# Cross-attention and routed experts on one core: the query rows turned once, split by chunk, and stacked by way of DRAM in whole rows

## The chip, the cores and the metric

The program runs on one core of a Trainium2 chip. The metric is the device time of one execution in microseconds. A profile is of one execution; a time given as a median is over several.

## What is computed

Two batches of 2048 tokens with 512 values each; a context of 128 keys per batch; 16 heads of 32 dims; six experts, two for each token. Everything is float32.

```python
# attention: keys and values are the context itself
q = layernorm(x).reshape(N, Q, 16, 32); k = v = ctx.reshape(N, 128, 16, 32)
energy = where(mask == 0, -1e20, einsum('nqhd,nkhd->nhqk', q, k))
x = x + einsum('nhqk,nkhd->nqhd', softmax(energy / sqrt(512)), v).reshape(N, Q, 512) @ W_out.T
# experts, with a router that takes the two best of six
h = gelu(einsum('btd,edh->bteh', layernorm(x), w1))
x = x + einsum('bteh,ehd,bte->btd', h, w2, expert_weights)
```

## The kernel before

It has three stages one after the other: the attention (0 to about 265 us of the profile), a middle (output projection, second layer norm, router), and the experts. The change touches the attention alone.

**Tiling.** Tokens are taken in 8 blocks of 512 (four tiles of 128), batches in turn. The 512 values of a row are four chunks of 128, so a chunk has four heads. A *unit* is one block with one chunk; there are 32, and there are as many token tiles.

**Split numbers.** Products with float32 precision are made of two parts: a high part rounded to float32r and a low part, the rest. For the scores, the 96 rows of a head's operand are stacked as high, low, high (32 partitions each) in `qst`, against keys stacked to match in `kss`; two further rows carry the mask, two more the token's maximum, high and low.

**The pipeline.** `attention_loop` runs the same `step(i, s)` on every engine, and in step s a stage with lag L works on unit (or tile) s - L:

```python
        L_LOAD, L_STAT, L_NORM, L_TR = -2, 0, 1, 2
        L_UNIT, L_MAX, L_MT, L_SC, L_PV, L_DIV, L_STORE = 6, 8, 9, 10, 11, 12, 13
        SP_AHEAD = 2
```

STAT: mean and variance of a token tile (VectorE), 1/sqrt (POOL). NORM: `xhi`, the normalised rows rounded (ScalarE), the same unrounded `xn` (VectorE), the rest `xlo` (POOL). TR: TensorE turns the tile, four 128x128 transposes for each of `xhi` and `xlo`; ScalarE copies them out of PSUM as `qth` and `qtl`; SP stores them in DRAM (`qhi_d`, `qlo_d`), where the four tiles of a block come together as rows of 512 tokens in runs of 512 B. UNIT: SP loads a unit's rows into `qst` by three DMAs (L508 to L510) of 256 KB, each into 32 partitions. MAX: token scores (`scores_by_token`, L1395, 16 matmuls to a unit, four to a tile) and their maxima per token and head (L1030, VectorE), split by POOL (`nmhl`). MT: TensorE turns the maxima (L1424), ScalarE copies them (`mhl`, L855), SP's DMA (L492) puts them into the last two rows of `qst`. SC: scores again, key by token, less the maximum (`scores_by_key`, L1403), and the exponentials (L842). PV: sums of the exponentials (L1452) and the weighted values (L1456); 1/sum as exp(-ln) by ScalarE (L883, L886). DIV: one Newton step for 1/sum on VectorE in two instructions (`newton`, L1042 and L1044), and the product `atT` (L1053). STORE: SP writes `atT` to `att_d` (L497).

**The order within a step** is written out by hand for each engine, and every engine takes it strictly in that order. TensorE: scores by key of heads 0 and 1; token scores of tiles 0 and 1; transposes of the maxima; scores by key of heads 2 and 3; TR; token scores of tiles 2 and 3; PV. Token scores have two PSUM banks, so those of tile 2 wait for the maxima of tile 0. VectorE: newton; maxima of tile 0; `atT`; maxima of tile 1; STAT; NORM; maxima of tiles 2 and 3. SP works two steps ahead of the lag in name (`SP_AHEAD`), so that step s of SP goes with step s - 2 of the engines: load of x; DMA of the maxima; store of `att_d`; the three loads of `qst`; the two stores of q. The loads of a unit wait for the stores of q (`q_out`) and for the scores by key that last read the same quarter of `qst` (`sc_ready`).

Of the kernel before, what the change touches and what calls it, by code (L numbers as in the profile page):

```python
# [31 lines left out]
P = 128  # L32
# [7 lines left out]
def xattn_moe(nc, x, ctx_in, mask, w_out, proj_w, anchors, routing_temp, w1, w2, out):  # L40
# [51 lines left out]
    with ctx:  # L92
# [45 lines left out]
        xhi = sb("xhi", [P, 2, emb])  # L138
        xlo = sb("xlo", [P, 2, emb])
        xn = sb("xn", [P, 2, emb])  # L140
        qth = sb("qth", [P, 2, kchunks, P])
        qtl = sb("qtl", [P, 2, kchunks, P])
# [4 lines left out]
        newton = sb("newton", [P, blk])  # L147
# [21 lines left out]
        x2 = sb("x2", [P, 2, 4, emb])  # L169
        woH = sb("woH", [P, kchunks, emb], F32R)  # L170
# [93 lines left out]
        B_TH, B_TL, B_MX, B_SC, B_NUM, B_DEN = 0, 1, 2, 4, 6, 7  # L264
# [26 lines left out]
        xhi_done, xn_done, xlo_done = sem("xhi_done"), sem("xn_done"), sem("xlo_done")  # L291
        th_ready, tl_ready = sem("th_ready"), sem("tl_ready")
        qth_done, qtl_done = sem("qth_done"), sem("qtl_done")
# [64 lines left out]
        L_LOAD, L_STAT, L_NORM, L_TR = -2, 0, 1, 2  # L358
        L_UNIT, L_MAX, L_MT, L_SC, L_PV, L_DIV, L_STORE = 6, 8, 9, 10, 11, 12, 13
# [78 lines left out]
        def _(sp):  # L438
# [42 lines left out]
            def step(i, s):  # L481

                w, n, t = at(i, s, 0)
                if live(w, ntile):
                    after(sp, xhi_done, w - 3)
                    after(sp, xn_done, w - 3)
                    sp.dma_start(xin[:, t, :], x_t[block_of(i, s, 0), t, :, :]).then_inc(x_in[t], 16)
# [12 lines left out]
                if live(u, ntile):  # L500
                    if isinstance(u, int) and u == 0:
                        sp.wait_ge(s_row1, 2)
                    for k in range(4):
                        sp.wait_ge(q_out[k], 32 * (n + 1))
                    apart(sp, s_sync)
                    after(sp, sc_ready, hpg * (u - 3))
                    q3 = qhi_d[n, g, :, :].rearrange("(h r) t -> r h t", r=HD)
# [3 lines left out]
                                 qlo_d[n, g, :, :].rearrange("(h r) t -> r h t", r=HD)).then_inc(q_in[g], 16)  # L511
# [121 lines left out]
        def _(pool):  # L633
# [54 lines left out]
            def step(i, s):  # L688

                w, n, t = at(i, s, L_STAT)  # L690
                if live(w, ntile):
                    pool.wait_ge(mv_done, w + 1)
                    after(pool, xhi_done, w - 3)
# [4 lines left out]
                    pool.wait_ge(rstd_done, 2 * w + 2)  # L698
                    apart(pool, s_pool)
                    nc.gpsimd.tensor_scalar(nmr1[:, t, :], mv1[:, t, 0:1], rstd1[:, t, :], -1.0, ALU.mult, ALU.mult)\  # L700
                      .then_inc(nmr_done, 1)

# [11 lines left out]
                w, n, t = at(i, s, L_NORM)  # L714
                if live(w, ntile):
                    pool.wait_ge(xn_done, w + 1)
                    pool.wait_ge(xhi_done, w + 1)
                    after(pool, tl_ready, w - 1)
                    nc.gpsimd.tensor_tensor(xlo[:, t % 2, :].bitcast(F32R), xn[:, t % 2, :], xhi[:, t % 2, :], ALU.subtract)\
                      .then_inc(xlo_done, 1)  # L720
# [92 lines left out]
        def _(act):  # L813
# [31 lines left out]
            def step(i, s):  # L845
# [5 lines left out]
                if live(m, ntile):  # L851
# [3 lines left out]
                    nc.scalar.activation(mhl[:, mg % 2, :], ps[0:2 * hpg, B_TL, :], ACT.Copy).then_inc(mt_done, 1)  # L855
# [3 lines left out]
                f, fn, ft = at(i, s, L_NORM)  # L859
                if live(f, ntile):  # L860
                    act.wait_ge(nmr_done, f + 1)
                    act.wait_ge(x_in[ft], 16 * (fn + 1))
                    after(act, th_ready, f - 1)
                    after(act, xlo_done, f - 1)
                    nc.scalar.activation(xhi[:, ft % 2, :].bitcast(F32R), xin[:, ft, :], ACT.Identity,
                                         bias=nmr1[:, ft, :], scale=rstd1[:, ft, :]).then_inc(xhi_done, 1)

                w, wn, wt = at(i, s, L_TR)
                if live(w, ntile):
                    _, pn, pt = at(i, s, L_TR + 2)  # L870
                    act.wait_ge(th_ready, w + 1)
                    after(act, q_out[pt], 32 * (pn + 1))
                    nc.scalar.activation(qth[:, wt % 2, :, :], ps[:, B_TH, :].rearrange("p (k t) -> p k t", k=kchunks),
                                         ACT.Copy).then_inc(qth_done, 1)
                    act.wait_ge(tl_ready, w + 1)
                    nc.scalar.activation(qtl[:, wt % 2, :, :], ps[:, B_TL, :].rearrange("p (k t) -> p k t", k=kchunks),
                                         ACT.Copy).then_inc(qtl_done, 1)
# [98 lines left out]
        def _(dve):  # L976
# [57 lines left out]
            def step(i, s):  # L1034
# [30 lines left out]
                if live(f, ntile):  # L1065
                    dve.wait_ge(rstd_done, 2 * f + 2)
                    after(dve, xlo_done, f - 1)
                    nc.vector.tensor_scalar(xn[:, ft % 2, :], xin[:, ft, :], mv1[:, ft, 0:1], rstd1[:, ft, :],
# [283 lines left out]
        def _(pe):  # L1352
# [53 lines left out]
            def step(i, s):  # L1406
# [12 lines left out]
                if live(m, ntile):  # L1419
                    w = at(i, s, L_TR + 1)[0]  # L1420
                    pe.wait_ge(nml_done, m + 1)
                    pe.wait_ge(qtl_done, min(w + 1, ntile) if isinstance(w, int) else w + 1)
                    for t in range(4):
                        last = nc.tensor.transpose(ps[0:2 * hpg, B_TL, t * P:(t + 1) * P], nmhl[:, mg % 2, t, :], ident[:])  # L1424
# [4 lines left out]
                w, n, t = at(i, s, L_TR)  # L1429
                if live(w, ntile):  # L1430
                    pe.wait_ge(xhi_done, w + 1)
                    after(pe, qth_done, w)
                    for c in range(kchunks):
                        last = nc.tensor.transpose(ps[:, B_TH, c * P:(c + 1) * P], xhi[:, t % 2, c * P:(c + 1) * P], ident[:])
                    last.then_inc(th_ready, 1)
                    pe.wait_ge(xlo_done, w + 1)
                    after(pe, qtl_done, w)
                    if live(m, ntile):
                        pe.wait_ge(mt_done, m + 1)
                    for c in range(kchunks):  # L1440
# [165 lines left out]
```

## Time and profile before

| | us |
|---|---|
| median of 3 runs | 819.68 (818.59 to 821.65) |
| the profiled execution | 818.2, span 816.4 |
| PE busy | 635.1 (78% of the span) |
| DVE busy | 500.9 (61%) |
| ACT busy | 355.8 (44%) |
| POOL busy | 340.7 (42%) |

The span is the time from the first to the last instruction; 1.8 us of the execution lie around it. Busy shares are over all three stages. Times within the profile count from the span's start. PE is TensorE, DVE VectorE, ACT ScalarE, POOL GpSimd, SP SyncE, which issues DMAs; SPq is SP's queue. L1395 is line 1395 of the kernel.

### The profile page before, as it was taken

Reading aid. Unit: us, or ns where it says so; the run is one execution under the profiler, and the core shown is the slowest. Engines: PE = TensorE matmul, PEld = TensorE weight load, DVE = VectorE, ACT = ScalarE, POOL = GpSimd, SP = SyncE. Lnnn points to the kernel's source line nnn. Section 1 sums busy time; section 2 is a strip of 40 time slices with the busy share of each in tenths; the row PEclk is TensorE's granted clock in tenths of the full one; section 3 lists DMA queues with packets and bytes.
Section 4 is the critical chain, followed back from the end, with each engine's and each line's share of the span. In section 5 each row is a group of like instructions: output and inputs, shape, how many; then the busy total and the mean of one; then the engine's idle time right before and its main releaser. Section 6 shows DMA issues by size and latency. Waiting matters only on the chain.

```text
span 816.4 us, 15640 instructions
## 1 busy us (share of the span) xinstructions
PE 635.1 (78%) x4084; PEld 501.7 (61%) x4085; DVE 500.9 (61%) x1035; ACT 355.8 (44%) x675; POOL 340.7 (42%) x468
## 2 busy tenths in 40 slices
PE   2679999999997888836747645899999999999200
PEld 2566666666552666624636544799999988888100
DVE  7458888888766548526347523555555567667465
ACT  4758877777667165405224221233333333333000
POOL 6643444444100245704707356222222445544474
PEclk9999999999999899967959567999999999999755
DMA  5899999998764698999998825666566688888787
GB/s 181 234 275 264 273 270 272 269 270 235 222 176 151 213 369 294 90 103 285 161 157 125 75 52 79 142 194 193 193 180 194 193 280 264 290 280 264 238 278 246
DMA packets 125333, 173.97 MB, mean 213 GB/s; under 512 B 23382, under 2 KB 59350, under 8 KB 125276
## 3 DMA queue, kind: packets, MB, share of 16 engines
q1 hardware_dynamic: 112188, 137.07, 62.0%
q0 software_dynamic: 13088, 36.22, 16.6%
q8 instruction: 26, 0.43, 0.3%
q14 instruction: 31, 0.25, 0.1%
HBM read 102.83 MB, written 69.88 MB: 212 GB/s over the span
## 4 chain that ended last, share of the span: by engine, by line
PE 39%; DMA 21%; DVE 12%; issue 12%; ACT 7%; POOL 5%; SPq 2%; DVEq 1%; POOLq 0%; ACTq 0%
DMA atL<-att_d 8%; PE ps L1452 4%; DMA y_d<-ysb 3%; PE ps L1395 3%; PE ps L1556 3%; PE ps L1557 3%; PE ps L1558 3%; PE ps L1577 3%; PE ps L1579 3%; PE ps L1578 3%; PE ps L1545 3%; DVE nmax L1030 3%; DMA xn_d<-xn 2%; DVE newton L1042 2%; ACT rden L886 2%
## 5 line engine op out<-in xcount | busy, mean ns | idle before, releaser
L732 POOL DMA_INDIRECT xg<-xn_d,pidx x74 | 70.4, 952 | 153.2 <-DMA pidx<-perm_d 123.0
L956 ACT ACTIVATE xgH<-ps 128x512 fp32r<-128x512 f32 x74 | 44.3, 598 | 126.8 <-PE ps L1545 124.8
L1556 PE MATMUL ps<-w1H,xgH 128*128 x296 | 90.4, 305 | 1.8 <-DVE xgL L1298 1.6
L1395 PE MATMUL ps<-kss,qst 98*128 98x256 f32 x512 | 81.9, 295 | 12.0 <-DVE nmax L1030 8.8
L1030 DVE TENSOR_REDUCE nmax<-ps 128x4 f32<-128x512 f32 x128 | 83.6, 675 | 10.7 <-PE ps L1395 10.7
L1558 PE MATMUL ps<-w1L,xgH 128*128 x296 | 83.8, 283 | 0.0
L1557 PE MATMUL ps<-w1H,xgL 128*128 x296 | 83.7, 283 | 0.0
L1395 PEld LDWEIGHTS ps<-kss,qst 98*128 98x128 f32 x512 | 69.4, 190 | 23.2 <-DVE nmax L1030 17.4
L784 POOL DMA_INDIRECT yg<-y_d,sidx x64 | 64.3, 1005 | 40.2 <-issue 18.2
L1298 DVE TENSOR_TENSOR xgL<-ps,xgH 128x512 fp32r<-128x512 f32 x74 | 51.1, 690 | 40.6 <-ACT xgH L956 40.5
L764 POOL DMA_INDIRECT perm_d<-token,place_now x64 | 63.0, 984 | 23.1 <-issue 20.2
L1311 DVE COPY ysb<-ps 128x512 f32<-128x512 f32 x74 | 51.1, 690 | 32.8 <-PE ps L1579 26.9
L842 ACT ACTIVATE prob<-ps 128x512 f32<-128x512 f32 x128 | 68.3, 583 | 5.4 <-PE ps L1403 5.2
L1577 PE MATMUL ps<-w2H,hH 128*128 x148 | 64.7, 437 | 0.4 <-DVE hL L1304 0.4
L1545 PE MATMUL ps<-ident,xg 128*128 128x128 f32 x296 | 46.1, 279 | 23.8 <-DMA xg<-xn_d,pidx 21.2
L1304 DVE TENSOR_TENSOR hL<-ps,hH 128x256 fp32r<-128x256 f32 x74 | 31.3, 423 | 50.0 <-ACT hH L969 50.0
L1472 PE MATMUL ps<-woH,atH 128*128 128x512 f32 x128 | 56.5, 441 | 6.8 <-DVE atL L1157 4.5
L1545 PEld LDWEIGHTS ps<-ident,xg 128*128 128x128 f32 x296 | 36.9, 142 | 35.9 <-DMA xg<-xn_d,pidx 22.1
L1556 PEld LDWEIGHTS ps<-w1H,xgH 128*128 128x128 f32 x296 | 56.8, 192 | 3.3 <-issue 3.3
L963 ACT ACTIVATE gel<-ps 128x256 f32<-128x256 f32 x74 | 28.5, 385 | 69.6 <-PE ps L1558 64.7
L1579 PE MATMUL ps<-w2L,hH 128*128 x148 | 58.5, 396 | 0.0
L1578 PE MATMUL ps<-w2H,hL 128*128 x148 | 57.8, 391 | 0.0
(182 smaller groups left out, 1496.3 us busy)
## 6 DMA issues: line engine op xcount, KB each, us to landing
y_d<-ysb SPq DMA_DIRECT2D x74, 256.0 KB
qst<-qhi_d SPq DMA_DIRECT2D x64, 256.0 KB, 3.7
xin<-in_x SPq DMA_DIRECT2D x32, 256.0 KB, 4.3
qhi_d<-qth SPq DMA_DIRECT2D x32, 256.0 KB, 4.3
qlo_d<-qtl SPq DMA_DIRECT2D x32, 256.0 KB, 4.5
qst<-qlo_d SPq DMA_DIRECT2D x32, 256.0 KB, 4.3
att_d<-atT SPq DMA_DIRECT2D x32, 256.0 KB, 2.1
atL<-att_d SPq DMA_DIRECT2D x16, 512.0 KB, 4.9
```

The costliest lines, as they stand in the source:

```text
L732: nc.gpsimd.indirect_dma_start(xg[:, p, :], None, xn_d[b], bass.IndirectOffsetOnAxis(ap=pidx[:, p, :], axis=0)).then_inc(xg_in[p], 16)
L784: nc.gpsimd.indirect_dma_start(yg[:, k, z, :], None, y_d[b], bass.IndirectOffsetOnAxis(ap=sidx[:, k, z:z + 1], axis=0))\
L842: nc.scalar.activation(prob[:, g % 2, h, :], ps[:, B_SC + h % 2, :], ACT.Exp, scale=scale)\
L1030: nc.vector.tensor_reduce(nmax[:, g % 2, t, :], ps[:, B_MX + t % 2, :].rearrange("p (h k) -> p h k", h=hpg), axis=AX.X, op=ALU.max, negate ...
L1395: last = mm(ps[:, B_MX + t % 2, o:o + 2 * keys], qst[0:R_MAX, g, h, t * P:(t + 1) * P], kss[0:R_MAX, stack, c:c + 2 * keys], start=(h % 2 ...
L1545: last = nc.tensor.transpose(ps[:, B_X + p, c * P:(c + 1) * P], xg[:, r, c * P:(c + 1) * P], ident[:])
L1556: mm(o, xgH[:, p, c, :], w1h[:, cols], start=(c == 0), stop=False)
L1557: mm(o, xgL[:, p, c, :], w1h[:, cols], start=False, stop=False)
L1558: last = mm(o, xgH[:, p, c, :], w1l[:, cols], start=False, stop=(c == kchunks - 1))
L1577: mm(o, hH[:, p, c, :], w2h[:, cols], start=(c == 0), stop=False)
L1578: mm(o, hL[:, p, c, :], w2h[:, cols], start=False, stop=False)
L1579: last = mm(o, hH[:, p, c, :], w2l[:, cols], start=False, stop=(c == halves - 1))
```

## The change

Normalised rows are no longer split before they are turned. VectorE writes `xn` for a whole block (two blocks are kept), with the heads of a chunk interleaved: value d of head h goes to place 4 d + h of the chunk. TR now works on a unit, not on a tile: when the four tiles of a block are there, TensorE turns one chunk of them by four transposes into one bank (512 tokens). ScalarE copies the bank twice, rounded (`qth`) and unrounded (`qt`); POOL subtracts (`qtl`). SP stores each as 128 whole rows of 2 KB. In DRAM, row 4 r + h is dim r of head h, so that the load of a unit finds the four rows of one partition beside each other (8 KB). `xhi`, `xlo` and `nmr1` go. The lags become L_TR = 5 and L_UNIT = 7; SP now has the stores of q behind the loads as before, by unit. Newton's first half writes its product into the bank of the sums in PSUM, and the second half reads it there, so the next unit's sums wait for the second half (`2 * v`) instead of the first (`2 * v - 1`). The banks of TR and of the turned maxima are now separate.

```diff
-        L_LOAD, L_STAT, L_NORM, L_TR = -2, 0, 1, 2
-        L_UNIT, L_MAX, L_MT, L_SC, L_PV, L_DIV, L_STORE = 6, 8, 9, 10, 11, 12, 13
+        L_LOAD, L_STAT, L_NORM, L_TR = -2, 0, 1, 5
+        L_UNIT, L_MAX, L_MT, L_SC, L_PV, L_DIV, L_STORE = 7, 8, 9, 10, 11, 12, 13
...
# SP, step
                 if live(u, ntile):
...
-                    for k in range(4):
-                        sp.wait_ge(q_out[k], 32 * (n + 1))
+                    sp.wait_ge(q_out[g], 32 * (n + 1))
                     apart(sp, s_sync)
                     after(sp, sc_ready, hpg * (u - 3))
-                    q3 = qhi_d[n, g, :, :].rearrange("(h r) t -> r h t", r=HD)
+                    apart(sp, s_sync)
+                    q3 = qhi_d[n, g, :, :].rearrange("(r h) t -> r h t", r=HD)
                     sp.dma_start(qst[0:HD, g, :, :].bitcast(F32), q3).then_inc(q_in[g], 16)
                     sp.dma_start(qst[2 * HD:3 * HD, g, :, :].bitcast(F32), q3).then_inc(q_in[g], 16)
                     sp.dma_start(qst[HD:2 * HD, g, :, :].bitcast(F32),
-                                 qlo_d[n, g, :, :].rearrange("(h r) t -> r h t", r=HD)).then_inc(q_in[g], 16)
+                                 qlo_d[n, g, :, :].rearrange("(r h) t -> r h t", r=HD)).then_inc(q_in[g], 16)
+
+                u, n, g = at(i, s, L_TR + SP_AHEAD)
+                if live(u, ntile):
+                    sp.wait_ge(qth_done, u + 1)
+                    apart(sp, s_sync)
+                    sp.dma_start(qhi_d[n, g, :, :], qth[:, g % 2, :]).then_inc(q_out[g], 16)
+                    sp.wait_ge(qtl_done, u + 1)
+                    apart(sp, s_sync)
+                    sp.dma_start(qlo_d[n, g, :, :], qtl[:, g % 2, :]).then_inc(q_out[g], 16)
...
-                w, n, t = at(i, s, L_TR + SP_AHEAD)
-                if live(w, ntile):
-                    sp.wait_ge(qth_done, w + 1)
-                    sp.dma_start(qhi_d[n, :, :, t * P:(t + 1) * P].rearrange("k p t -> p k t"), qth[:, t % 2, :, :])\
-                      .then_inc(q_out[t], 16)
-                    sp.wait_ge(qtl_done, w + 1)
-                    sp.dma_start(qlo_d[n, :, :, t * P:(t + 1) * P].rearrange("k p t -> p k t"), qtl[:, t % 2, :, :])\
-                      .then_inc(q_out[t], 16)
# POOL, step (nmr1 and xlo go)
+                u, n, g = at(i, s, L_TR)
+                if live(u, ntile):
+                    pool.wait_ge(qt_done, u + 1)
...
+                    nc.gpsimd.tensor_tensor(qtl[:, g % 2, :].bitcast(F32R), qt[:, g % 2, :], qth[:, g % 2, :], ALU.subtract)\
+                      .then_inc(qtl_done, 1)
# ScalarE, step (xhi and the copies by tile go)
+                u, un, ug = at(i, s, L_TR)
+                if live(u, ntile):
+                    act.wait_ge(tr_ready, u + 1)
...
+                    nc.scalar.activation(qth[:, ug % 2, :].bitcast(F32R), ps[:, B_TR, :], ACT.Copy).then_inc(qth_done, 1)
...
+                    nc.scalar.activation(qt[:, ug % 2, :], ps[:, B_TR, :], ACT.Copy).then_inc(qt_done, 1)
# VectorE, step
-                    nc.vector.tensor_tensor(newton[:], ps[:, B_DEN, :], rden[:, dg % 2, :], ALU.mult).then_inc(newton_done, 1)
+                    nc.vector.tensor_tensor(ps[:, B_DEN, :], ps[:, B_DEN, :], rden[:, dg % 2, :], ALU.mult).then_inc(newton_done, 1)
                     dve.wait_ge(newton_done, 2 * d + 1)
-                    nc.vector.scalar_tensor_tensor(newton[:], newton[:], 2.0, rden[:, dg % 2, :], ALU.subtract, ALU.mult)\
+                    nc.vector.scalar_tensor_tensor(newton[:], ps[:, B_DEN, :], 2.0, rden[:, dg % 2, :], ALU.subtract, ALU.mult)\
                       .then_inc(newton_done, 1)
...
-                    nc.vector.tensor_scalar(xn[:, ft % 2, :], xin[:, ft, :], mv1[:, ft, 0:1], rstd1[:, ft, :],
+                    nc.vector.tensor_scalar(xn[:, batch_of(s, L_NORM), ft, :].rearrange("p (g d h) -> p g h d", g=kchunks, h=hpg),
+                                            xin[:, ft, :].rearrange("p (g h d) -> p g h d", g=kchunks, h=hpg), mv1[:, ft, 0:1], rstd1[:, ft, :],
                                             ALU.subtract, ALU.mult).then_inc(xn_done, 1)
# TensorE, step (the eight transposes by tile go)
+                u, n, g = at(i, s, L_TR)
+                if live(u, ntile):
+                    pe.wait_ge(xn_done, 4 * n + 4)
+                    after(pe, qt_done, u)
+                    for t in range(4):
+                        last = nc.tensor.transpose(ps[:, B_TR, t * P:(t + 1) * P],
+                                                   xn[:, batch_of(s, L_TR), t, g * P:(g + 1) * P], ident[:])
+                    last.then_inc(tr_ready, 1)
...
-                    after(pe, newton_done, 2 * v - 1)
+                    after(pe, newton_done, 2 * v)
```

## Rows read from the trace of the kernel before

**Rows 1.** Windows: span, busy us (x instructions) by engine, granted clock, DMA share, GB/s
```profile
26.00:46.00 20.00, 12.11 (x99) 10.76 (x98) 12.20 (x25) 12.60 (x24) 11.82 (x23) 1.00 0.96 272
...
50.30:54.40 4.10, 4.10 (x18) 3.38 (x19) 2.52 (x5) 2.06 (x4) 0.00 (x0) 0.59 0.70 230
...
133.00:161.00 28.00, 26.66 (x196) 17.76 (x195) 24.10 (x42) 22.05 (x41) 11.14 (x24) 1.00 0.94 273
```

**Rows 2.** What PE waited for, 60 to 250 us: total, times, longest
```profile
PE ps L1395 <- DVE nmax L1030: 8.8, 25, 0.5
PE ps L1403 <- DMA qst<-mhl: 0.2, 1, 0.2
```

**Rows 3.** Timeline of one step, the pace: start, us, engine, line, operation [idle before]
```profile
145.46 0.69 DVE L1042 TENSOR_TENSOR newton<-ps,rden 128x512 f32<-128x512 f32 x1 [1.01 <-ACT rden L886]
...
146.19 1.01 DVE L1044 SCALAR_TENSOR_TENSOR newton<-newton,rden 128x512 f32<-128x512 f32 x1
...
148.32 0.68 DVE L1030 TENSOR_REDUCE nmax<-ps 128x4 f32<-128x512 f32 x1
...
149.72 1.07 PE L1452 MATMUL ps<-prob,ones 128*32 128x512 f32 x8
```

**Rows 4.** The same timeline, from token scores to the next step's
```profile
145.29 1.11 PE L1395 MATMUL ps<-kss,qst 98*128 98x256 f32 x8
...
146.24 0.60 PE L1424 MATMUL ps<-ident,nmhl 128*8 128x128 f32 x4
...
147.59 0.66 SPq L492 DMA_DIRECT2D qst<-mhl  x1
...
148.51 0.36 SPq L497 DMA_DIRECT2D att_d<-atT  x1
...
149.29 0.36 SPq L508 DMA_DIRECT2D qst<-qhi_d  x1
...
150.23 0.38 SPq L510 DMA_DIRECT2D qst<-qlo_d  x1
...
152.15 1.11 PE L1395 MATMUL ps<-kss,qst 98*128 98x256 f32 x8
```

**Rows 5.** The page's DMA issues: KB each, median us from issue to landing
```profile
qst<-qlo_d SPq DMA_DIRECT2D x32, 256.0 KB, 4.3
att_d<-atT SPq DMA_DIRECT2D x32, 256.0 KB, 2.1
```

**Rows 6.** The loads of xin (L487), whole span: landing
```profile
DMA to landing us min/median/max: 2.5/4.3/7.3
```

**Rows 7.** The third load of qst (L510), 213 to 245 us: landing
```profile
DMA to landing us min/median/max: 4.2/4.2/4.5
```

**Rows 8.** Timeline in the fill and at the last unit's first token scores
```profile
31.60 0.35 SPq L508 DMA_DIRECT2D qst<-qhi_d  x1
...
34.88 0.44 SPq L508 DMA_DIRECT2D qst<-qhi_d  x1
...
50.24 0.30 PEld L1403 LDWEIGHTS ps<-qst,kss 100*128 100x128 f32 x2 [3.91 <-DMA qst<-mhl]
...
50.82 1.72 PE L1395 MATMUL ps<-kss,qst 98*128 98x256 f32 x8
...
52.34 1.05 PE L1424 MATMUL ps<-ident,nmhl 128*8 128x128 f32 x4
...
245.28 1.12 PE L1395 MATMUL ps<-kss,qst 98*128 98x256 f32 x8
```

**Rows 9.** Groups by form on PE, 63 to 265 us: busy, mean ns
```profile
L1441 PE MATMUL ps<-ident,xlo 128*128 128x128 f32 x88 | 13.8, 279 | 0.0
```

**Rows 10.** Groups by form on DVE, 0 to 268 us
```profile
L1044 DVE SCALAR_TENSOR_TENSOR newton<-newton,rden 128x512 f32<-128x512 f32 x32 | 30.7, 959 | 1.1
...
L1068 DVE TENSOR_SCALAR xn<-xin,mv,rstd 128x512 f32<-128x512 f32 x32 | 17.6, 549 | 1.5 <-POOL rstd L697 1.5
```

**Rows 11.** Newton's second half (L1044), whole span: ns min/median/max
```profile
L1044 DVE SCALAR_TENSOR_TENSOR newton<-newton,rden x32: 691/1088/1470, 64.0 to 263.9; 128x512 f32<-128x512 f32 x32
```

More of the change, by code:

```diff
@@ L137, in xattn_moe @@
         xin = sb("xin", [P, 4, emb])
[L138 to L142, printed above, removed]
+        xn = sb("xn", [P, 2, 4, emb])
+        qth = sb("qth", [P, 2, blk])
+        qtl = sb("qtl", [P, 2, blk])
         qst = sb("qst", [P, 4, hpg, blk], F32R)
@@ L146, in xattn_moe @@
         rden = sb("rden", [P, 2, blk])
-        newton = sb("newton", [P, blk])
         atT = sb("atT", [P, 2, blk])
@@ L169, in xattn_moe @@
         x2 = sb("x2", [P, 2, 4, emb])
+        cursor.append(cursor[0])
+        cursor[0] -= size_of([P, 4, emb])
+        qt = sb("qt", [P, 2, blk])
+        newton = sb("newton", [P, blk])
+        cursor[0] = cursor.pop()
         woH = sb("woH", [P, kchunks, emb], F32R)
@@ L484, in step @@
                 if live(w, ntile):
-                    after(sp, xhi_done, w - 3)
                     after(sp, xn_done, w - 3)
@@ L692, in step @@
                     pool.wait_ge(mv_done, w + 1)
-                    after(pool, xhi_done, w - 3)
+                    after(pool, xn_done, w - 3)
                     apart(pool, s_pool)
@@ L712, in step @@
                                             nmhl[:, g % 2, :, 0:hpg], ALU.subtract).then_inc(nml_done, 1)
[L714 to L720, printed above, removed]
+                u, n, g = at(i, s, L_TR)
+                if live(u, ntile):
+                    pool.wait_ge(qt_done, u + 1)
+                    _, pn, pg = at(i, s, L_TR + 2)
+                    after(pool, q_out[pg], 32 * (pn + 1))
+                    apart(pool, s_pool)
+                    nc.gpsimd.tensor_tensor(qtl[:, g % 2, :].bitcast(F32R), qt[:, g % 2, :], qth[:, g % 2, :], ALU.subtract)\
+                      .then_inc(qtl_done, 1)
             attention_loop(pool, step, L_MAX, setup)
@@ L854, in step @@
                     after(act, m_in[pg], 16 * (pn + 1))
-                    nc.scalar.activation(mhl[:, mg % 2, :], ps[0:2 * hpg, B_TL, :], ACT.Copy).then_inc(mt_done, 1)
+                    nc.scalar.activation(mhl[:, mg % 2, :], ps[0:2 * hpg, B_MT, :], ACT.Copy).then_inc(mt_done, 1)
                 if live(v, ntile):
                     exps(v, g, (2, 3))
[L859 to L877, printed above, removed]
+                u, un, ug = at(i, s, L_TR)
+                if live(u, ntile):
+                    act.wait_ge(tr_ready, u + 1)
+                    _, pn, pg = at(i, s, L_TR + 2)
+                    after(act, q_out[pg], 32 * (pn + 1))
+                    nc.scalar.activation(qth[:, ug % 2, :].bitcast(F32R), ps[:, B_TR, :], ACT.Copy).then_inc(qth_done, 1)
+                    act.wait_ge(qth_done, u + 1)
+                    after(act, qtl_done, u - 1)
+                    nc.scalar.activation(qt[:, ug % 2, :], ps[:, B_TR, :], ACT.Copy).then_inc(qt_done, 1)
                 d, dn, dg = at(i, s, L_PV)
@@ L1066, in step @@
                     dve.wait_ge(rstd_done, 2 * f + 2)
-                    after(dve, xlo_done, f - 1)
-                    nc.vector.tensor_scalar(xn[:, ft % 2, :], xin[:, ft, :], mv1[:, ft, 0:1], rstd1[:, ft, :],
+                    after(dve, tr_ready, 4 * (fn - 1))
+                    nc.vector.tensor_scalar(xn[:, batch_of(s, L_NORM), ft, :].rearrange("p (g d h) -> p g h d", g=kchunks, h=hpg),
+                                            xin[:, ft, :].rearrange("p (g h d) -> p g h d", g=kchunks, h=hpg), mv1[:, ft, 0:1], rstd1[:, ft, :],
                                             ALU.subtract, ALU.mult).then_inc(xn_done, 1)
@@ L1419, in step @@
                 if live(m, ntile):
-                    w = at(i, s, L_TR + 1)[0]
                     pe.wait_ge(nml_done, m + 1)
-                    pe.wait_ge(qtl_done, min(w + 1, ntile) if isinstance(w, int) else w + 1)
+                    after(pe, mt_done, m)
                     for t in range(4):
-                        last = nc.tensor.transpose(ps[0:2 * hpg, B_TL, t * P:(t + 1) * P], nmhl[:, mg % 2, t, :], ident[:])
+                        last = nc.tensor.transpose(ps[0:2 * hpg, B_MT, t * P:(t + 1) * P], nmhl[:, mg % 2, t, :], ident[:])
                     last.then_inc(mt_ready, 1)
@@ L1427, in step @@
                     scores_by_key(v, stack, g, (2, 3))
[L1429 to L1440, printed above, removed]
-                        last = nc.tensor.transpose(ps[:, B_TL, c * P:(c + 1) * P], xlo[:, t % 2, c * P:(c + 1) * P], ident[:])
-                    last.then_inc(tl_ready, 1)
+                u, n, g = at(i, s, L_TR)
[6 more added lines that the diff above has]
+                    last.then_inc(tr_ready, 1)
                 if live(a, ntile):
```

11 lines of the change are left out of this document (3 added, 8 removed).

## The prediction

> **What bounds the kernel now.** I read the windows first, then the waits of TensorE, the timeline of one step, and last the landings of the transfers and the fill. The attention loop is a pipeline of steps: each step carries one unit (a block of 512 tokens, one chunk of four heads) through each stage. In the loaded part the loop has PE busy 26.66 of 28 us and the DMA engines at 0.94 of their time [rows 1], which looks like a TensorE or a DMA bound. The waits say otherwise: TensorE's only long wait is 8.8 us in 25 pieces, for VectorE's maxima, and the only other one is 0.2 us [rows 2]. One step of the timeline shows the circle behind that: newton's second half (146.19, 1.01 us), the maxima of the second token tile (148.32), the token scores held for them, the sums (149.72), Ln, Exp, and newton again [rows 3]. A step is 6.86 us: its first token scores start at 145.29, the next step's at 152.15 [rows 4]. So TensorE has only some 0.4 us per step to spare, and VectorE, ScalarE and the sums set the pace.
>
> The timeline also holds a second chain, which costs nothing today. The first token scores of a step (145.29) come before the transposes of the maxima (146.24) in TensorE's order; ScalarE copies those; SP issues their DMA (147.59), then the store of att_d (148.51), then three loads of qst (149.29 to 150.23) [rows 4]. The last of them lands 4.3 us after its issue in the median [rows 5], at 154.5. Those loads are for the token scores two steps on, at 159.0, so there are 4.5 us to spare, and no wait for them is on TensorE's list.
>
> **The change, part by part.** *The loads of qst.* TR moves from stage 2 to 5 and UNIT from 6 to 7, while MAX stays at 8. SP's order within a step still has the loads behind the maxima's DMA and att_d's store. So unit u is now loaded in the step of the token scores of unit u-1, behind a DMA that waits for transposes standing behind those very scores, and it is needed by the first token scores of the next step. One trip round this chain is now one step, where it was two. Its length, from [rows 4, 5]: scores to the maxima's DMA 2.30 (145.29 to 147.59); to att_d's store 0.92; to the first load 0.78, of which I take off 0.10 because three of four waits on q_out go; to the third load 0.94; landing 4.3. Sum 9.14, say 9.1 us, against 6.86. The uncertain term is the landing, since no row has 8 KB runs into 32 partitions. Upper bound: today's 4.3. Lower: 2.5, the quickest load of 256 KB (xin, 128 partitions) [rows 6], or even 2.1, that of att_d's store [rows 5]. I take 4.3, because late in the loop, when neither x nor q is being stored or loaded beside it, the same load still takes 4.2 [rows 7]: it isn't a busy queue that makes it slow, and three times 256 KB into 32 partitions stay three times 256 KB into 32 partitions. Even with 2.1 the trip is 6.94 us, no shorter than a step is now.
>
> The Trainium skill (SBUF — State Buffer, "Door 1: The DMA port swizzle") says that the rate of a DMA depends on how many of 16 ports its partitions reach, and by its table 32 neighbouring partitions reach 8. By that the run length doesn't matter here and 4.3 stays; the trace agrees so far that 4.2 is what remains without other traffic.
>
> *The number of steps.* From the token scores of unit 2 (50.82) to those of unit 31 (245.28) are 29 steps in 194.46 us, 6.71 each [rows 4, 8]. At 9.1: 263.9, so +69.4.
>
> *Fill and end.* The first loads go out at 31.60 and 34.88, one SP step apart [rows 8]. UNIT is one step later, so the first load goes at about the second's time: +3.3. Loads 3, 4 and 5 have no att_d store ahead of them (0.36 us, and the 0.26 between the DMA before it and its start [rows 4]), which is 0.6 us less each: -1.8. The end (units 28 to 31 leaving) I take as it was, since its steps load nothing. Sum +70.9.
>
> *TensorE's clock.* With 9.1 us per step TensorE, which needs some 6 us of it (6.86 less 0.4 of waiting and some 0.4 for four transposes), stands still for nearly 3 us before each step's first token scores. The trace has one such stop: 3.91 us ahead of 50.24. After it the granted clock is 0.59 over the stretch, in which both of its levels lie (2.4 and 1.2 GHz), and eight token scores take 1.72 instead of 1.11 us, four transposes 1.05 instead of 0.60 [rows 1, 4, 8]: together 1.05 us, on the chain. Between 26 and 46 us, with stops under 2 us, the clock stayed at its upper level [rows 1]. Three us lies between, so 0 to 1.05 us per step; I take a quarter, 0.25, since after a slow step TensorE stands still for less: 29 x 0.25 = +7.3.
>
> *What is taken away.* Four of eight transposes of the queries per step (279 ns each in the mean, [rows 9]), ScalarE's xhi, POOL's nmr, and half of newton's trouble: L1044 takes 691 ns at best and 1,088 in the median, 1,470 at most, 959 in the mean [rows 10, 11]; reading PSUM instead of a second SBUF tile it should take what L1042 does, 0.69 us [rows 3]. Today that is on the pace-setting circle: (959 - 691) ns x 32 = 8.6 us. With a 9.1 us trip it buys nothing, as the circle (6.86 less some 0.4 of being held up) then ends 2.6 us before the next scores. L1068's write with a stride of four elements (0.55 us now [rows 10]; at worst the 1.0 us that a tile costs when L1044 is held up, at best nothing more) and L1042's write into PSUM (0.69 now; no row has VectorE writing PSUM, from nothing to 0.3 us more, the excess that a held-up L1044 shows) hide in the same 2.6 us. If that cover were gone, newton's would count in full, some 10 us over 32 steps, and L1068's not before nmax's copies are late. POOL's new subtraction qtl stands where xlo stood and is as long; SP waits for it with its last store, then loads x, and is back at the maxima's DMA well within 9.1 us. The stores of q (2 KB runs instead of 512 B) come after the loads in SP's order, and go while nothing waits for them: nothing.
>
> Sum: +70.9 + 7.3 = +78.2 on the profiled execution's 818.2 us (span 816.4): 896.4. The median of the runs is 1.5 above that execution: 898.
>
> **Rivals.** *The loads land faster.* Larger contiguous runs bring the last load down to 2.5 to 3.4 us after its issue, the quickest load and half way to it. For: the xin minimum [rows 6]. Against: the 4.2 of [rows 7]. The trip is then 7.3 to 8.2 us, hardly any stop of TensorE is long: 29 x 7.3 to 8.2 - 194.5 + 1.5 = +20 to +46, so 840 to 866; I name 853.
>
> *Not slower.* The place is the same, the third load: if it landed within 1.8 us of its issue, the trip would be 6.65 us and the old circle would decide, with newton freed. That gives 818.2 - 8.6 + 3.3, 814 with the median's 1.5. For: newton's second half does lose 0.3 to 0.4 us to something [rows 10, 11]. Against: the quickest kind of transfer of 256 KB, att_d's store, takes 2.1 in the median [rows 5].
>
> The Trainium skill (SBUF — State Buffer, "SBUF: two separate sides") speaks for that rival: a VectorE operation with two SBUF inputs and a GpSimd one that reads SBUF share a port pair, one blocking the other, and newton's second half would lose one of its inputs there. The trace's 691 against 1,088 ns agrees [rows 11]; by that rule alone the time would be 814.
>
> *Much slower.* TensorE's clock stays low in most steps, or the 8 KB rows land later than 4.3 us: above 921.
>
> **How the numbers follow.** The forecast holds from a landing of 4.0 without any loss to the clock (29 x 8.85 - 193.0 = +64, 884) to the full 1.05 us (+101, 921): chance 0.73. Faster loads 0.13, much slower 0.09, not slower 0.05. 898 is the likeliest's; its own range 884 to 921. For 8 in 10 the range goes down to the middle of the faster loads: 852 to 921. Half a per cent, about 4 us, is what a measurement here can tell from no change. Faster by more 0.03, within it 0.02, slower 0.95.
>
> **What would show it.** In the profile after, TensorE's list of waits should be led by the token scores waiting for qst's last load, some 2 to 3 us each about 29 times; starts of the first token scores about 9.2 us apart; newton's second half constant at 0.69; SP's loads behind the maxima's DMA and att_d's store; the last load landing some 4.3 us after its issue; in some steps eight token scores of 1.7 us. The stages behind the loop should be shifted, not changed. Wrong I would be if the last load landed in under 2 us, or if SP issued the loads ahead of the maxima's DMA.

## The result and the profile after

The changed kernel takes 921.58 us (median of 10 runs, 915.54 to 925.18); the kernel before, on the same chip, 819.99. The ratio is 1.124, 95% interval 1.120 to 1.128: slower by 102 us, where 78 were forecast. The profiled execution is a little long for this kernel (928.7 us, span 926.9).

The windows of the changed kernel (span, busy time with instruction counts by engine, granted clock, DMA share, GB/s) show the loop between 63 and 340 us, then the beginning of each of the two steps that are shown further down:

```profile
63.00:340.00 277.00, 204.66 (x1215) 135.05 (x1213) 152.88 (x258) 136.09 (x248) 63.00 (x124) 0.84 0.57 172
...
163.40:166.20 2.80, 2.80 (x13) 2.48 (x14) 1.61 (x3) 0.00 (x0) 0.00 (x0) 0.50 0.30 113
173.90:175.40 1.50, 1.50 (x13) 1.41 (x14) 0.80 (x2) 0.00 (x0) 0.00 (x0) 1.00 0.56 179
```

Before, TensorE was busy for 95% of such a stretch, at full clock, and the DMA engines for 94% [rows 1]. Now it is 74% at a clock of 0.84, with the DMA at 57%. No engine is full, so what is left is a chain of waits. All of TensorE's waits between 60 and 340 us, and the first of SP's:

```profile
PE ps L1385 <- DMA qst<-qlo_d: 74.8, 28, 4.0
```

```profile
SPq L494 <- ACT mhl L853: 115.5, 28, 7.1
```

The waits for the maxima [rows 2] are gone from the list. The only one now is that of the first token scores (L1385) for the third load of their unit, 28 times, and 2.7 us each. SP stands just as often at the maxima's DMA (L494) until ScalarE has copied the maxima. Two steps in the timeline (start, us, what; in brackets the idle time before), in the places of [rows 4]:

```profile
163.33 2.07 PE L1385 MATMUL ps<-kss,qst 98*128 98x256 f32 x8 [4.00 <-DMA qst<-qlo_d]
165.20 1.06 PE L1413 MATMUL ps<-ident,nmhl 128*8 128x128 f32 x4
166.29 0.59 ACT L853 ACTIVATE mhl<-ps 8x512 f32<-8x512 f32 x1 [6.08 <-PE ps L1413]
166.91 0.64 SPq L494 DMA_DIRECT2D qst<-mhl  x1
...
168.45 0.35 SPq L510 DMA_DIRECT2D qst<-qhi_d  x1
...
169.37 0.36 SPq L512 DMA_DIRECT2D qst<-qlo_d  x1
...
173.82 1.21 PE L1385 MATMUL ps<-kss,qst 98*128 98x256 f32 x8 [1.98 <-DMA qst<-qlo_d]
174.88 0.60 PE L1413 MATMUL ps<-ident,nmhl 128*8 128x128 f32 x4
175.51 0.59 ACT L853 ACTIVATE mhl<-ps 8x512 f32<-8x512 f32 x1 [2.78 <-PE ps L1413]
176.12 0.66 SPq L494 DMA_DIRECT2D qst<-mhl  x1
...
177.93 0.35 SPq L510 DMA_DIRECT2D qst<-qhi_d  x1
...
178.85 0.37 SPq L512 DMA_DIRECT2D qst<-qlo_d  x1
...
183.50 1.21 PE L1385 MATMUL ps<-kss,qst 98*128 98x256 f32 x8 [2.13 <-DMA qst<-qlo_d]
```

Read it as a ring: scores, transposes of the maxima, copy, SP, loads, and the next step's scores. The first step takes 10.49 us, the second 9.68. They differ in the first leg: eight scores and four transposes take 2.07 and 1.06 us at the lower of TensorE's two levels (0.50, 1.2 GHz) after 4.00 us of standing still, and 1.21 and 0.60 at the upper one (1.00, 2.4 GHz). From unit 2 (50.79) to unit 31 (342.48) the 29 steps take 291.7 us, 10.06 each, where it was 6.71.

The page's landings and the groups of VectorE in the loop (busy, mean ns, idle time before), which answer to [rows 5, 10]:

```profile
qst<-qlo_d SPq DMA_DIRECT2D x32, 256.0 KB, 4.5
att_d<-atT SPq DMA_DIRECT2D x32, 256.0 KB, 2.0
```

```profile
L1057 DVE TENSOR_SCALAR xn<-xin,mv,rstd 128x512 f32<-128x512 f32 x32 | 24.4, 763 | 0.6 <-POOL rstd L699 0.6
L1030 DVE TENSOR_TENSOR ps<-ps,rden 128x512 f32<-128x512 f32 x32 | 22.4, 700 | 46.9 <-ACT rden L874 46.9
L1032 DVE SCALAR_TENSOR_TENSOR newton<-ps,rden 128x512 f32<-128x512 f32 x32 | 22.1, 692 | 1.1
```

### The profile page after: what moved, and what is told of

The parts are those of the page before. It is cut to its first block, busy times and chain, and to the rows that moved or that the text cites. A ratio compares the mean times of both kernels' runs of the same rounds, so it can differ in the third digit from the quotient of the medians.

```text
span 926.9 us, 15213 instructions
## 1 busy us (share of the span) xinstructions
PE 664.0 (72%) x3956; PEld 522.5 (56%) x3957; DVE 501.7 (54%) x1035; ACT 338.7 (37%) x643; POOL 332.7 (36%) x436
## 4 chain that ended last, share of the span: by engine, by line
DMA 37%; PE 31%; SPq 9%; issue 8%; DVE 7%; ACT 4%; POOL 3%; DVEq 0%; POOLq 0%; ACTq 0%
DMA qst<-qlo_d 15%; DMA atL<-att_d 8%; PE ps L1385 6%; DMA y_d<-ysb 5%; PE ps L1539 2%; PE ps L1413 2%; DMA xn_d<-xn 2%; PE ps L1540 2%; PE ps L1541 2%; PE ps L1528 2%; PE ps L1562 2%; PE ps L1560 2%; PE ps L1561 2%; SPq L494 2%; ACT mhl L853 2%
## 5 line engine op out<-in xcount | busy, mean ns | idle before, releaser
L1385 PE MATMUL ps<-kss,qst 98*128 98x256 f32 x512 | 102.8, 359 | 89.9 <-DMA qst<-qlo_d 89.9
L1385 PEld LDWEIGHTS ps<-kss,qst 98*128 98x128 f32 x512 | 89.7, 256 | 103.8 <-issue 58.6
L1018 DVE TENSOR_REDUCE nmax<-ps 128x4 f32<-128x512 f32 x128 | 85.9, 685 | 108.5 <-PE ps L1385 108.2
L853 ACT ACTIVATE mhl<-ps 8x512 f32<-8x512 f32 x32 | 18.8, 587 | 130.6 <-PE ps L1413 130.6
L697 POOL TENSOR_SCALAR vare<-mv 128x1 f32<-128x1 f32 x32 | 7.1, 223 | 161.6 <-DVE mv L1064 161.4
```

The source lines that it names most:

```text
L1018: nc.vector.tensor_reduce(nmax[:, g % 2, t, :], ps[:, B_MX + t % 2, :].rearrange("p (h k) -> p h k", h=hpg), axis=AX.X, op=ALU.max, negate ...
L1385: last = mm(ps[:, B_MX + t % 2, o:o + 2 * keys], qst[0:R_MAX, g, h, t * P:(t + 1) * P], kss[0:R_MAX, stack, c:c + 2 * keys], start=(h % 2 ...
```

## The experiments

They ran in three batches of four, each batch on one chip; the kernel before, run beside them, took 832, 836 and 839 us in the median. So ratios are compared, and steps, which hardly depend on the chip (6.71 us above, 6.72 in experiment 12). "A step" is the mean of the 29 from unit 2 to unit 31. My theory: the ring closes in one step because UNIT moved to 7 while MAX stayed. The main rival: the new form of the rows (8 KB runs, turned once, strided writes) is slow in itself.

**1. Loads back at 6.**

```diff
-        L_UNIT, L_MAX, ... = 7, 8, ...
+        L_UNIT, L_MAX, ... = 6, 8, ...
```

> The kernel after with the loads of qst one stage earlier (UNIT 6 instead of 7), all else of the change kept. Theory (the trip from one unit's token scores over the maxima's DMA and the loads to the next unit's token scores became one step instead of two): the waits of the token scores for the third load vanish, the step falls to the 6.4 us that the drain of the kernel before shows, 29 x (6.71 - 6.40) = 9 us less than before: 811, between 805 and 820. Rival (rows of 8 KB, the strided write of xn or newton in PSUM are what costs): the step stays above 8 us and the time above 860.

Ratio 1.013 (1.008 to 1.018), a step 6.81 us. Ninety per cent of the loss is gone, but the step is not the 6.4 us expected, the kernel isn't faster than before, and one wait is new. TensorE's first, and SP's first two, between 60 and 250 us:

```profile
PE ps L1393 <- DMA qst<-mhl: 19.6, 21, 2.1
```

```profile
SPq L342 <- DMA qlo_d<-qtl: 50.0, 26, 3.4
SPq L494 <- ACT mhl L853: 13.5, 19, 2.0
```

With TR at 5 and UNIT at 6 the loads of every unit follow the stores of its own rows by one SP step. Before (2 and 6), where a block's rows are complete with its fourth tile, it was one step for the block's first unit and two to four for the others; with 7 it is two. SP waits for those stores to land, so that its loads, its stores and the load of x go out just ahead of the next maxima's DMA. That DMA is not sent late: in 24 of the 30 units from unit 2 on it goes out 0.03 us after ScalarE's copy, for which SP itself has to wait 19 times. It lands late: TensorE still waits for it 3.2 to 4.5 us after its issue; the last unit's, with none of these transfers ahead of it, is there after 2.25 us. That the transfers ahead are the cause is argued from this, and not tested. So 7 is not a mistake alone: it gives the stores time, and takes it from the loads.

**2. Only the stage, in the kernel before** (2 KB runs, old rows, old Newton).

```diff
-        L_UNIT, ... = 6, ...
+        L_UNIT, ... = 7, ...
```

> The kernel before with UNIT at 7 instead of 6 and nothing else, so rows of 2 KB are loaded as before. Theory: the same trip as in the kernel after, about 9.5 us and more where the TensorE clock falls, so some 95 us slower than before: 915, between 895 and 935. Rival (the form of the rows is what makes the loads late): the third load of 2 KB rows lands as before and the time stays under 850.

Ratio 1.115 (1.107 to 1.124), a step 9.98 us, with the same wait (the only one of TensorE's between 60 and 250 us, 43.5 us in 19 pieces). The landings of the third load from 60 to 340 us, in this kernel and then in the changed one:

```profile
DMA to landing us min/median/max: 3.9/4.4/5.1
```

```profile
DMA to landing us min/median/max: 3.9/4.5/5.8
```

One digit accounts for nearly all of the loss, and the rival falls: runs of 2 KB and of 8 KB land alike.

**3. Only the Newton step in PSUM, in the kernel before.**

```diff
-  tensor_tensor(newton[:], ps[:, B_DEN, :], rden..., ALU.mult)
+  tensor_tensor(ps[:, B_DEN, :], ps[:, B_DEN, :], rden..., ALU.mult)
-  scalar_tensor_tensor(newton[:], newton[:], 2.0, rden...)
+  scalar_tensor_tensor(newton[:], ps[:, B_DEN, :], 2.0, rden...)
-  after(pe, newton_done, 2 * v - 1)
+  after(pe, newton_done, 2 * v)
```

> The kernel before with newton's product kept in the bank of the sums in PSUM, nothing else. Theory (newton's second half is on the circle that sets the step, and is held up while GpSimd works): its mean falls from 0.96 to 0.69 us, 32 x 0.27 = 8.6 us, time 811, between 807 and 815. Rival (VectorE's write into PSUM is dearer, or the next unit's sums, which now wait for the second half, take the gain): no change, 817 to 823.

Ratio 0.990 (0.986 to 0.994), a step 6.44 us. VectorE's groups up to 262 us:

```profile
L1042 DVE TENSOR_TENSOR ps<-ps,rden 128x512 f32<-128x512 f32 x32 | 22.4, 700 | 39.1 <-ACT rden L886 39.1
L1044 DVE SCALAR_TENSOR_TENSOR newton<-ps,rden 128x512 f32<-128x512 f32 x32 | 22.1, 691 | 1.1
```

The second half falls from 959 [rows 10] to 691 ns and the write into PSUM takes 700 ns, where the one to SBUF took 0.69 us [rows 3]. The 29 steps are 7.6 us shorter, of the 8.3 us that the two halves together take less in the whole loop: what is saved lies on the ring that sets the pace.

**4. The changed kernel with TensorE kept busy.** Fourteen transposes of no use stand behind the key scores in each step, ahead of the wait for the loads.

```diff
+                if live(v, ntile) and live(a, ntile):
+                    after(pe, mt_done, at(i, s, L_MT)[0])
+                    for t in range(14):
+                        nc.tensor.transpose(ps[:, B_MT, ...], ident[:], ident[:])
```

> The kernel after with 14 more transposes of the identity per step on TensorE, ahead of its wait for the loads (2.1 us of work without use, in a stall of 2.3 to 3.8 us). Theory (half of the steps pay 1.27 us because the granted clock falls after the stall, a mean of 0.72 per step): the clock stays at its upper level in the loop, every step takes 9.5 us, 29 x 0.5 to 0.7 = 15 to 20 us less than after: 904, between 898 and 910. Rival (the step is as long as the loads make it, and the clock costs nothing): no gain, 918 to 926.

Ratio 1.113 (1.107 to 1.119), some 9 us below the changed kernel's 1.124. I took the legs of the ring from the timeline, over the 27 steps from unit 4 on. In the changed kernel 16 of them run the leg from the first scores to the maxima's DMA at the lower clock, nine throughout and seven in part; it takes 3.42 us in their mean, and 2.33 in the other 11. Here it is 5 of 27, and the leg's mean falls from 2.97 to 2.53 us. A step takes 9.59 us in the mean of all 29, which is 0.46 us less, so that the clock accounts for nearly all of it. The loop gains 13.5 us, less than I expected, since some steps still begin slow.

**5. Loads at 6 and turning at 4**, so that the loads follow the stores by two steps, as in the changed kernel.

```diff
-        L_LOAD, L_STAT, L_NORM, L_TR = -2, 0, 1, 5
+        L_LOAD, L_STAT, L_NORM, L_TR = -2, 0, 1, 4
-        L_UNIT, ... = 7, ...
+        L_UNIT, ... = 6, ...
```

> The changed kernel with the unit's loads back at step 6 and the turning of the rows at step 4 instead of 5, so that the stores of a unit are again two steps ahead of its loads. Theory (the whole loss was the stages: first the loads one step after the maxima, then, with the loads at 6, the wait for stores that left only one step before): both waits go, a step takes what it takes before with the new Newton alone, 6.4 to 6.5 us, the 29 steps 186 to 190 us against 194.5 before, and the ratio to before is 0.983 to 0.997. Rival (the turned rows themselves cost something: rows of 8 KB, the strided write of the normalised rows, the 512-column turning): a step stays near the 6.8 us of the run with the loads at 6, and the ratio is 1.005 to 1.015.

Ratio 1.021 (1.015 to 1.027), a step 7.08 us in the mean: neither forecast came true. TensorE's first wait from 60 to 250 us:

```profile
PE ps L1423 <- DVE xn L1057: 14.3, 6, 2.7
```

Most steps take 6.45 us, as the theory had it, but about one in four takes 7.6 to 11.5. A turn needs all four token tiles of a block, and at 4 the last of them is normalised in the very same step, late in VectorE's order. I had overlooked that.

**6. Maxima and all behind it one step later**, loads at 7.

```diff
-        L_UNIT, L_MAX, ..., L_STORE = 7, 8, 9, 10, 11, 12, 13
+        L_UNIT, L_MAX, ..., L_STORE = 7, 9, 10, 11, 12, 13, 14
```

> The changed kernel with every stage from the maxima on one step later (9 to 14) and the loads left at 7, turning at 5: all distances behind the turning as in the kernel before, at the price of one more step of depth. Theory: steps of 6.4 to 6.5 us as in the run with the turning at 4, but everything behind the loop one step later, so 6 to 7 us above that run: ratio 0.992 to 1.005. Rival (turned rows cost something in themselves): 6.8 us per step and a ratio of 1.012 to 1.025.

Ratio 1.001 (0.997 to 1.004), a step 6.56 us (6.45 in most). With the loads again two steps ahead of their use, and two behind the stores, the turned rows cost the loop nothing.

**7. As 5, with the old Newton.**

```diff
(experiment 5, and the lines of experiment 3 put back)
```

> The run with the turning at 4, with the Newton step back in SBUF. Theory: the rows turned once are worth nothing by themselves, all that this version gains is the Newton step's 7.6 us; so this one is 6 to 9 us above it, ratio to before 0.994 to 1.004. Rival one (the freed ScalarE, GpSimd and TensorE work is worth something): ratio below 0.99. Rival two (GpSimd now has fewer operations next to VectorE, so the old Newton no longer suffers): Newton's second half 0.7 to 0.8 us on average instead of 0.96, and the same time as with the new Newton within 2 us.

Ratio 1.028 (1.023 to 1.033), a step 7.30 us. That is 0.007 above experiment 5 in the ratio, about what Newton is worth in experiment 3, but the two intervals overlap, so it is not clear of the noise. The absolute ratio missed, as that of 5 had. The second rival fell: the second half takes 0.88 us in the mean, where the rival had 0.7 to 0.8, and where steps follow each other at the old pace it again takes up to 1.16 us (VectorE, whole span, min/median/max ns):

```profile
L1032 DVE SCALAR_TENSOR_TENSOR newton<-newton,rden x32: 691/693/1161, 66.1 to 283.3; 128x512 f32<-128x512 f32 x32
```

**8. Loads first in SP's step**, stages as changed.

```diff
+ (wait for q_out and sc_ready, the three loads)
  (maxima's DMA, store of att_d)
- (wait for q_out and sc_ready, the three loads)
```

> The changed kernel, stages as changed (loads at 7), with the three loads of a unit moved ahead of the maxima's DMA and the attention store in SyncE's step. The loads then no longer wait for the maxima of the step before; SyncE comes to them after the low halves' store of the step before. Theory (the loss is the chain through SyncE's wait for the maxima's copy): steps of 7.0 to 7.8 us, 29 steps in 203 to 226 us, ratio 1.01 to 1.05. Rival (one step of distance is too little whatever stands ahead of the loads, since their buffer comes free or their data land too late): steps of 9 us and more, ratio 1.09 or above.

Ratio 1.036 (1.030 to 1.042), a step 7.46 us. At the same stage the loads no longer stand behind SP's wait for the copy, and three quarters of the loss is gone. What TensorE now waits for is the maxima's DMA, which goes out behind the loads (30.8 us in 18 pieces between 60 and 250 us).

**9. Transposes of the maxima ahead of the first token scores**, the rest as changed.

```diff
+ (transposes of the maxima)
  (wait for q_in, token scores of tiles 0 and 1)
- (transposes of the maxima)
```

> The changed kernel, its stages as changed (loads at 7), with one move in TensorE's step: the four transposes of the maxima go ahead of the first eight token scores, instead of behind them. Theory (the trip closes in one step because the transposes of the maxima stand behind token scores that wait for the loads): the transposes no longer wait for loads, the trip is maxima's copy 0.6 and 0.2, SyncE's 0.9 and 1.8 and 0.9, landing 4.5, then 6.9 from the token scores through the rest of the step to the next transposes, about 15.6 us, and closes only every second step: 7.6 to 8.2 us per step, 29 steps 220 to 238 us (291.7 as changed), ratio 1.04 to 1.075. Rival (the landing within one step of time is the limit, wherever the transposes stand): steps stay at 9.5 to 10.1 us and the ratio above 1.10.

Ratio 1.043 (1.036 to 1.049), a step 7.76 us. The same timeline in this kernel:

```profile
173.57 1.21 PE L1385 MATMUL ps<-kss,qst 98*128 98x256 f32 x8 [0.93 <-DMA qst<-qlo_d]
174.49 0.64 SPq L494 DMA_DIRECT2D qst<-mhl  x1
...
177.06 0.36 SPq L512 DMA_DIRECT2D qst<-qlo_d  x1
...
179.54 0.60 PE L1407 MATMUL ps<-ident,nmhl 128*8 128x128 f32 x4
...
180.32 0.57 ACT L853 ACTIVATE mhl<-ps 8x512 f32<-8x512 f32 x1
...
181.52 1.22 PE L1385 MATMUL ps<-kss,qst 98*128 98x256 f32 x8 [1.38 <-DMA qst<-qlo_d]
181.91 0.65 SPq L494 DMA_DIRECT2D qst<-mhl  x1
```

The transposes (179.54) run while the scores (181.52) still wait. No transfer is shorter and no stage has moved, yet a step loses 2.3 us: it was the place in TensorE's queue that closed the ring in one step.

**10. Experiment 6 with the same move.**

```diff
(the lines of experiment 6, and those of experiment 9)
```

> The run with the maxima at 9, with the same move in TensorE's step. There TensorE is busy 12.16 of 13 us and each step has 0.84 us of idle time ahead of the key scores, for the maxima's DMA. Theory (that step is closed by the ring key scores, first token scores, transposes of the maxima, copy, SyncE, landing of 3.3 us, key scores, 6.45 us; the move takes the first token scores and some queue, 0.8 us, out of it): the step falls to TensorE's own 6.0 to 6.15 us, the 29 steps to 174 to 179 us, against 187 to 190, and the ratio to before is 0.983 to 0.993. Rival (the step is closed by VectorE's chain of maxima and Newton): steps stay at 6.4 us, ratio 0.997 to 1.005.

The rival was right: a step takes 6.47 us, ratio 0.997 (0.994 to 1.001). The timeline shows what it waits for:

```profile
164.77 0.70 DVE L1030 TENSOR_TENSOR ps<-ps,rden 128x512 f32<-128x512 f32 x1 [0.79 <-ACT rden L874]
...
165.51 0.69 DVE L1032 SCALAR_TENSOR_TENSOR newton<-ps,rden 128x512 f32<-128x512 f32 x1
...
167.31 0.68 DVE L1018 TENSOR_REDUCE nmax<-ps 128x4 f32<-128x512 f32 x1
...
168.05 0.74 PE L1385 MATMUL ps<-kss,qst 98*128 98x256 f32 x4 [0.26 <-DVE nmax L1018]
168.72 1.06 PE L1435 MATMUL ps<-prob,ones 128*32 128x512 f32 x8
...
169.85 0.60 ACT L871 ACTIVATE lnden<-ps 128x512 f32<-128x512 f32 x1 [0.97 <-PE ps L1435]
170.56 0.63 ACT L874 ACTIVATE rden<-lnden 128x512 f32<-128x512 f32 x1
...
171.22 0.70 DVE L1030 TENSOR_TENSOR ps<-ps,rden 128x512 f32<-128x512 f32 x1 [0.80 <-ACT rden L874]
```

Newton, maxima, scores held for them, sums, Ln, Exp, and Newton again: 6.45 us from 164.77 to 171.22, the ring of [rows 3] with the shorter Newton. TensorE's saved transposes show as idle time (0.26 us here).

**11 and 12. Experiment 3 and the kernel before once more**, on one chip with 9 and 10; no other edit.

> The kernel before with Newton in PSUM alone, once more, beside the two runs above and on one chip with them, to see what of the difference lies behind the attention loop. Theory: the stages behind the loop are the same in all versions, their length differs only from execution to execution: last Newton step at 256 us, the rest as long as in the kernel before within 4 us, ratio 0.986 to 0.994. Rival (the versions with turned rows leave something behind that makes the stages after the loop 5 to 10 us longer): the rest is 5 us or more shorter here than in the two runs above.

> The kernel before itself, for its profile on this chip: ratio 0.995 to 1.005; the stretch from the last Newton step to the end is what the other three are held against. Theory: 553 to 575 us, as long as in the other three within 4 us. Rival: 5 us or more shorter than in the two with turned rows.

Ratios 0.990 (0.987 to 0.993) and 0.997 (0.993 to 1.000). The first repeats experiment 3, the second shows how far a kernel lies from itself: 0.3 of the 1.0% may be that. From the last start of Newton's second half to the end of the span, in one execution each (that of experiment 7, 10 us above its kernel's median, left out):

| batch | old rows | turned rows |
|---|---|---|
| the result's profiles | before 552.5 | changed 564.1 |
| first | exp. 2 567.1, exp. 3 558.4 | exp. 1 568.0, exp. 4 565.2 |
| second | | exp. 5 575.1, exp. 6 576.0, exp. 8 581.8 |
| third | exp. 11 569.8, exp. 12 566.6 | exp. 9 583.7, exp. 10 580.0 |

In the third batch the rival held by this measure: the stages behind the loop are 10 to 17 us longer with turned rows. It would also explain why experiment 6, whose last Newton step comes at 257.0 us as against 256.5 in experiment 3, is no faster than before, and 10 not faster by the 9 us that its loop gained. In the first batch hardly anything of it is to be seen over the whole stretch, but one part of the middle shows it in every batch. The 208 TensorE instructions that begin some 50 us behind that Newton step, while the DMA engines are full (0.99 to 1.01 of their time in the four windows read: both of the result, and experiments 10 and 12), take 68.6 us before and 72.7 in the changed kernel. In the first batch they take 70.4 and 69.2 us with the old rows and 73.7 and 72.6 with the turned ones, in the third 72.5 and 72.4 against 74.9 and 74.8. I found no cause; it stays open.

## What the prediction had right, and which of its steps failed

**The mechanism was right, the sum was too small.** The change cost 102 us where 78 were forecast; the terms for the clock and for the landing fell short, and the stages behind the loop did not stay as they were. The bound before (the ring through Newton, maxima and sums) is confirmed by experiments 3 and 10. That the trip through the maxima would close in one step is confirmed from three sides: put the stage back (1, which then meets another wait), put only the stage in (2), or take either of two links out of the ring with the stage as changed (8, 9). The steps of 8 and 9 came out as worked out beforehand.

**The sizes were too small by 20 us in the loop** (291.7 against 271.2 us for the 29 steps). Leg by leg, means over the same 27 steps, in us:

| leg | forecast | measured |
|---|---|---|
| first scores to the maxima's DMA, with the clock | 2.30 + 0.25 | 2.97 |
| to the first load | 1.60 | 1.45 |
| to the third load | 0.94 | 1.05 |
| to the next first scores (landing) | 4.30 | 4.61 |
| sum | 9.39 | 10.08 |

*The clock term failed.* The prediction took "a quarter, 0.25", of a bound of 1.05 us. Here 16 of 27 steps lost 1.09 us on this leg, a mean of 0.65 over all. The share was wrong above all, 16 of 27 for a quarter, but so was the bound: the nine steps that run the leg at the lower level throughout lost 1.26. It had been read from a stop after which the eight scores took 1.72 us [rows 8]; at the lower level throughout they take 2.07. The reason for the quarter, that after a slow step TensorE stands still for less, does not hold long enough: the stop was 4.00 us, then 1.98, then 2.13, and other steps fall again. The 0.40 us that were missing are some 12 us over 29 steps. The Trainium skill (TensorE: Matmul & The Clock Gate, "HAM oscillation — how this bites in real kernels") describes a kernel whose wait for the next tile's data makes every tile start at the lower clock. The trace agrees in kind, with 16 of 27.

*The landing term failed too.* Its leg was 0.31 us longer, 9 us over 29 steps. Some 0.2 us of this is the landing itself (4.5 us in the median, where 4.3 was taken); the rest is the time from there to the first scores, which the sum left out. The end of the range should have gone above today's 4.3, not only below it. Experiment 2 confirms that the run length does not matter; that three loads into 32 partitions each are what makes the landing so long, no run tests. The Trainium skill's port table (SBUF — State Buffer, "Door 1: The DMA port swizzle") gives 32 neighbouring partitions 8 of the 16 ports, and has no run length in it. The trace agrees so far, with 4.4 us for runs of 2 KB and 4.5 for 8 KB.

*The fill* was forecast at +1.5 us and is nothing: unit 2's scores start at 50.79, as against 50.82 [rows 8]. Before, TensorE waited there 3.91 us for the maxima; the load's wait of 2.98 us lies in its place. The end, taken as it was, is 1.7 us longer: from the last unit's first scores to the last Newton step 20.36 us, where it was 18.64.

**What was taken away.** Newton's gain without the trip was put at 8.6 us, and experiment 3 found 7.6 in the steps and 1.0% in all. That it is worth nothing beside a 9 us trip held, but by more than the reason given: in experiment 2 the old form runs in 691 ns throughout, so at that pace nothing is lost that could be saved. GpSimd's rows show why. Before, each of the 20 second halves that took longer than 693 ns ran at the same time as POOL's subtraction `xlo`, and none of the other 12 did. The subtraction beside the 1.01 us of [rows 3], and then the same pair in experiment 3:

```profile
145.36 1.29 POOL L719 TENSOR_TENSOR xlo<-xn,xhi 128x512 fp32r<-128x512 f32 x1
```

```profile
147.45 1.30 POOL L719 TENSOR_TENSOR xlo<-xn,xhi 128x512 fp32r<-128x512 f32 x1
148.13 0.69 DVE L1044 SCALAR_TENSOR_TENSOR newton<-ps,rden 128x512 f32<-128x512 f32 x1
```

With one input in PSUM the second half runs beside the subtraction and loses nothing. In experiment 2 the two meet once, for 0.04 us. The Trainium skill (SBUF — State Buffer, "SBUF: two separate sides") has a VectorE operation with two SBUF inputs share a port pair with a GpSimd one that reads SBUF, and 959 falling to 691 ns agrees with it. L1068's strided write costs 763 against 549 ns [rows 10] and was hidden, as forecast.

**Behind the loop** the prediction had "shifted, not changed", which failed. The profiled executions differ there by 11.6 us. Since that execution lies 7.1 us above its median, part of this is chance; the rest is the open point above.

The rival "much slower" (above 921) named the clock staying low in most steps and a landing later than 4.3. Both came true, the first in 16 of 27 steps and the second by 0.2 us, and the time, 921.58, lies just above its border.

**The better version** is experiment 3: of all that the change does, only the Newton step pays, 0.990 twice. The turned rows do save TensorE work, but that does not shorten the step. The same window in experiment 6 and in experiment 3 shows it busy 12.16 and 13.00 of 13 us, at the same step of 6.45 us; with Newton shortened and the old rows TensorE has nothing to spare either:

```profile
152.00:165.00 13.00, 12.16 (x92) 7.87 (x88) 11.27 (x21) 9.74 (x19) 5.14 (x11) 1.00 0.96 286
```

```profile
152.00:165.00 13.00, 13.00 (x100) 8.72 (x96) 11.09 (x21) 10.88 (x21) 5.63 (x13) 1.00 0.98 272
```

## What to carry to other kernels

In a software pipeline, count the distance between a load and its use by walking the queues, not by subtracting stage numbers: a DMA issued behind a wait, for work that stands in its engine's queue behind the load's own consumer, closes a ring, and that ring sets the step. Moving one instruction past the waiting one can be worth as much as a whole stage. And where a new wait makes TensorE stand still in every step, price the lower clock in most steps, not in a few: here, with stops of 2 to 4 us, it was 16 of 27.

## What was not expected

VectorE writes its product over its own PSUM input in 700 ns, against the 0.69 us of the write to SBUF [rows 3]. A write with a stride of four elements costs 0.21 us on 512 elements. The small DMA of the maxima lands later in experiment 1, where stores and loads stand ahead of it: issued at 135.26, it was still awaited at 138.91:

```profile
135.26 0.66 SPq L494 DMA_DIRECT2D qst<-mhl  x1
...
138.91 0.73 PE L1393 MATMUL ps<-qst,kss 100*128 100x512 f32 x2 [1.12 <-DMA qst<-mhl]
```
